# Turning the quantised rows of a ternary feed-forward by transposing DMA instead of by TensorE

### What does this kernel compute?

```python
def _weight_quant(w):
    scale = 1.0 / jnp.clip(jnp.mean(jnp.abs(w)), 1e-05)
    return jnp.clip(jnp.round(w * scale), -1.0, 1.0) / scale

def _act_quant(x):
    scale = 127.0 / jnp.clip(jnp.max(jnp.abs(x), axis=-1, keepdims=True), 1e-05)
    return jnp.clip(jnp.round(x * scale), -128.0, 127.0) / scale

def _bitlinear(x, w):
    return jnp.einsum('bsi,oi->bso', _act_quant(x), _weight_quant(w))

gate = jax.nn.silu(_bitlinear(x, w_gate))      # x: 512 features, layer-normalised
up = _bitlinear(x, w_up)                       # 2048 inner features
return _bitlinear(gate * up, w_down)           # back to 512

x = x + _L0_ffn_ref(_layernorm(x, axis=-1), L0_ffn_w_gate, L0_ffn_w_up, L0_ffn_w_down)
```

### What was edited?

The x rows and the inner rows are turned by transposing DMA from SBUF to SBUF. The turns on TensorE, their PSUM banks and the ScalarE copies go. GpSimd rounds the inner rows in two halves of 1024 features, and each half has a transfer of its own with its own semaphores. The SP queue issues, in the iteration of tile n: a load of x rows, the first half of n, a load of residual rows, the second half of n, the x rows of n+2, and the store of n. The down product waits for each half apart.

```diff
@@ -1205,17 +1205,21 @@
     HALF = KC
 
     g_bank, u_bank = [banks[2], banks[6]], [banks[3], banks[7]]
-    tx_bank, th_bank, d_bank = banks[1][:].bitcast(BF16), [b[:].bitcast(BF16) for b in banks[4:6]], banks[0]
-    TH = IK // 8
+    th_bank, d_bank = [b[:].bitcast(BF16) for b in banks[4:6]], banks[0]
+    HALVES = 2
+    HK = IK // HALVES
 
     sum_bank = banks[7][:, SEQ:]
 
     (const_ready, x_loaded0, x_loaded1, r_loaded0, r_loaded1, stored0, stored1, bn_done, stats_ready, ln_step,
-     xn_ready, xmax_ready, xmax_step, xs_ready, x_round, xq_ready, tx_done, th_done, tx_out, th_out, g_done, silu_done, u_done,
+     xn_ready, xmax_ready, xmax_step, xs_ready, x_round, xq_ready, tx_out0, tx_out1, th_out00, th_out01, th_out10, th_out11,
+     g_done, silu_done, u_done,
      h_done, hmax_step, hpart_ready, hs_ready, hmax_ready, h_round, hq_ready, d_done, out_done) = [sem(n) for n in (
          "const_ready x_loaded0 x_loaded1 r_loaded0 r_loaded1 stored0 stored1 bn_done stats_ready ln_step "
-         "xn_ready xmax_ready xmax_step xs_ready x_round xq_ready tx_done th_done tx_out th_out g_done silu_done u_done "
+         "xn_ready xmax_ready xmax_step xs_ready x_round xq_ready tx_out0 tx_out1 th_out00 th_out01 th_out10 th_out11 "
+         "g_done silu_done u_done "
          "h_done hmax_step hpart_ready hs_ready hmax_ready h_round hq_ready d_done out_done").split()]
+    tx_out, th_out = (tx_out0, tx_out1), ((th_out00, th_out01), (th_out10, th_out11))
     x_loaded, r_loaded, stored = (x_loaded0, x_loaded1), (r_loaded0, r_loaded1), (stored0, stored1)
     first = [Element(0, n, tiles) for n in range(4)]
 
@@ -1280,7 +1284,7 @@
         load_slice(sp, 2, 2)
         load_slice(sp, 2, 3)
 
-    gone = {"x": (xn_ready, tiles), "xn": (xq_ready, tiles), "hidden": (h_round, tiles), "gates": (h_done, tiles * NC),
+    gone = {"x": (xn_ready, tiles), "xn": (xq_ready, tiles), "hidden": (h_round, tiles * HALVES), "gates": (h_done, tiles * NC),
             "gate bank": (silu_done, tiles * NC), "up bank": (h_done, tiles * NC), "all": (out_done, tiles)}
     made = {"rows": stored}
     AHEAD = 10
@@ -1295,9 +1299,22 @@
             wait_apart(sp, stored[el.par], prev.dma())
             sp.dma_start(resb[:, el.par], src).then_inc(r_loaded[el.par], 16)
 
+        def turn_x(el):
+            wait_apart(sp, u_done, (el.n - 1) * NC)
+            wait_apart(sp, xq_ready, el.n + 1)
+            sp.dma_start_transpose(xqT[:, el.par], xq[:, el.par]).then_inc(tx_out[el.par], 16)
+
+        def turn_h(el, half):
+            wait_apart(sp, d_done, el.n - 1)
+            wait_apart(sp, hq_ready, el.n * HALVES + half + 1)
+            sp.dma_start_transpose(hqT[:, el.par, half * HK:(half + 1) * HK],
+                                   hq[:, el.par, half * HK * P:(half + 1) * HK * P]).then_inc(th_out[half][el.par], 16)
+
         sp.wait_ge(prior.made["rows"][1], 16)
         for el in first[2:]:
             load_x(sp, el)
+        turn_x(first[0])
+        turn_x(first[1])
         sp.wait_ge(w_turned, 4 * HALF)
         load_res(first[0])
 
@@ -1306,8 +1323,12 @@
                 beside.sync_beside(sp, el.n)
             if el.has(4):
                 load_x(sp, el.plus(4))
+            turn_h(el, 0)
             if el.has(1):
                 load_res(el.plus(1))
+            turn_h(el, 1)
+            if el.has(2):
+                turn_x(el.plus(2))
             dst = rows(x_out, el)
             wait_apart(sp, out_done, el.n + 1)
             sp.dma_start(dst, resb[:, el.par]).then_inc(stored[el.par], 16)
@@ -1373,18 +1394,22 @@
             nc.gpsimd.tensor_scalar(xn[:, el.par], xn[:, el.par], xmax[:, el.par, 2:3], MAGIC,
                                     ALU.mult, ALU.add).then_inc(x_round, 1)
             wait_apart(pool, x_round, el.n + 1)
-            wait_apart(pool, tx_done, el.n - 1)
+            if not isinstance(el.n, int) or el.n > 1:
+                wait_apart(pool, tx_out[el.par], el.plus(-2).dma())
             nc.gpsimd.tensor_scalar(xq[:, el.par], xn[:, el.par], -MAGIC, 1.0,
                                     ALU.add, ALU.mult).then_inc(xq_ready, 1)
 
         def quantise_h(el):
             wait_apart(pool, hmax_step, el.n * 2 + 2)
-            nc.gpsimd.tensor_scalar(hround[:, el.par], hid[:, el.par], hmax[:, el.par, 2:3], MAGIC,
-                                    ALU.mult, ALU.add).then_inc(h_round, 1)
-            wait_apart(pool, h_round, el.n + 1)
-            wait_apart(pool, th_done, (el.n - 1) * TH)
-            nc.gpsimd.tensor_scalar(hq[:, el.par], hround[:, el.par], -MAGIC, 1.0,
-                                    ALU.add, ALU.mult).then_inc(hq_ready, 1)
+            for half in range(HALVES):
+                cut, n = slice(half * HK * P, (half + 1) * HK * P), el.n * HALVES + half + 1
+                nc.gpsimd.tensor_scalar(hround[:, el.par, cut], hid[:, el.par, cut], hmax[:, el.par, 2:3], MAGIC,
+                                        ALU.mult, ALU.add).then_inc(h_round, 1)
+                wait_apart(pool, h_round, n)
+                if not isinstance(el.n, int) or el.n > 1:
+                    wait_apart(pool, th_out[half][el.par], el.plus(-2).dma())
+                nc.gpsimd.tensor_scalar(hq[:, el.par, cut], hround[:, el.par, cut], -MAGIC, 1.0,
+                                        ALU.add, ALU.mult).then_inc(hq_ready, 1)
 
         quantise_x(first[0])
         rounded(pool, 2, 2)
@@ -1432,11 +1457,6 @@
         integer(act, 2, 0)
         integer(act, 2, 1)
 
-        def turned_x(el):
-            act.wait_ge(tx_done, el.n + 1)
-            nc.scalar.activation(xqT[:, el.par].rearrange("p k n -> p (k n)"), tx_bank[:, 0:DIM],
-                                 ACT.Copy).then_inc(tx_out, 1)
-
         def silus(el, cs):
             for c in cs:
                 act.wait_ge(g_done, el.n * NC + c + 1)
@@ -1446,15 +1466,7 @@
                 nc.scalar.activation(gate[:, c % 4], g_bank[c % 2][:], ACT.Silu, scale=xs[:, el.par, 0:1]) \
                     .then_inc(silu_done, 1)
 
-        def turned_h(el):
-            for m in range(IK // 8):
-                act.wait_ge(th_done, el.n * TH + m + 1)
-                nc.scalar.activation(hqT[:, el.par, 8 * m:8 * m + 8].rearrange("p k n -> p (k n)"),
-                                     th_bank[m][:], ACT.Copy).then_inc(th_out, 1)
-
-        turned_x(first[0])
         silus(first[0], range(NC))
-        turned_x(first[1])
         integer(act, 2, 2)
         integer(act, 2, 3)
 
@@ -1463,11 +1475,8 @@
                 silus(el.plus(1), range(NC - 1))
             if beside and number(el) == tiles - 1:
                 beside.scalar_units(act)
-            turned_h(el)
             if el.has(1):
                 silus(el.plus(1), range(NC - 1, NC))
-            if el.has(2):
-                turned_x(el.plus(2))
             if beside and number(el):
                 beside.scalar_beside(act, el.n)
 
@@ -1540,7 +1549,7 @@
     def vector(dve, beside=None):
         def hidden(el, steady=True):
 
-            wait_for(dve, h_round, el.n - 1)
+            wait_for(dve, h_round, (el.n - 1) * HALVES)
             dve.wait_ge(xs_ready, (el.n + 1) * 2)
             def largest(c):
                 dve.wait_ge(h_done, el.n * NC + c + 1)
@@ -1629,16 +1638,9 @@
     def tensor(pe, beside=None):
         turn(pe, [12, 13, 14, 15])
 
-        def turn_x(el):
-            pe.wait_ge(xq_ready, el.n + 1)
-            wait_for(pe, tx_out, el.n)
-            for k in range(KC):
-                last = nc.tensor.transpose(tx_bank[:, k * P:(k + 1) * P], xq[:, el.par, k * P:(k + 1) * P], ident[:])
-            last.then_inc(tx_done, 1)
-
         def gate_up(el, cs):
             if cs[0] == 0:
-                pe.wait_ge(tx_out, el.n + 1)
+                pe.wait_ge(tx_out[el.par], el.dma())
             for c in cs:
                 for w, bank, done, read in ((wg, g_bank, g_done, silu_done), (wu, u_bank, u_done, h_done)):
                     wait_for(pe, read, el.n * NC + c - 1)
@@ -1647,32 +1649,21 @@
                                                 start=(k == 0), stop=(k == KC - 1))
                     last.then_inc(done, 1)
 
-        def turn_h(el):
-            pe.wait_ge(hq_ready, el.n + 1)
-            wait_for(pe, th_out, el.n * TH)
-            if isinstance(el.n, int) and el.n == 0:
-                pe.wait_ge(w_out, len(turns))
-            for m in range(TH):
-                for k in range(8):
-                    c = (8 * m + k) * P
-                    last = nc.tensor.transpose(th_bank[m][:, k * P:(k + 1) * P], hq[:, el.par, c:c + P], ident[:])
-                last.then_inc(th_done, 1)
-
         def down(el, beside):
             wait_for(pe, out_done, el.n)
             if beside and number(el):
                 beside.tensor_beside(pe, el.n)
-            for m in range(TH):
-                pe.wait_ge(th_out, el.n * TH + m + 1)
-                for k in range(8 * m, 8 * m + 8):
+            if isinstance(el.n, int) and el.n == 0:
```

(9 more changed lines are left out.)

### What did one profiled run look like?

The page is one execution under the profiler, slowest core; times in us unless marked ns, Lnnn a source line. Parts: engine busy times, 40 slices in busy tenths (PEclk is TensorE's granted clock), DMA queues, the critical chain, the costliest instruction groups (busy, mean ns, idle before and its releaser), DMA issues.

```text
span 2071.3 us, 45846 instructions
## 1 busy us (share of the span) xinstructions
PE 1981.2 (96%) x14637; PEld 1520.1 (73%) x14684; DVE 1331.8 (64%) x4065; ACT 1060.1 (51%) x2745; POOL 848.0 (41%) x1437
## 2 busy tenths in 40 slices
PE   5999999999999799999997999999999999999998
PEld 4788888888887544444546788888888876788776
DVE  4777677777776677777773655556565566454475
ACT  3677767767768444444443444454444543222242
POOL 2454545545547555666552222212222213232254
PEclk8999999999999999999998999999999999999999
DMA  5131122122115312222312011211112135332131
GB/s 190 50 123 60 59 99 76 59 70 106 59 56 196 105 62 76 61 75 83 134 57 94 25 60 42 82 41 62 62 41 82 41 113 192 103 102 81 54 129 42
DMA packets 99005, 171.14 MB, mean 83 GB/s; under 512 B 11185, under 2 KB 21425, under 8 KB 98881
## 3 DMA queue, kind: packets, MB, share of 16 engines
q1 hardware_dynamic: 98880, 169.68, 24.2%
HBM read 136.08 MB, written 33.57 MB: 82 GB/s over the span
## 4 chain that ended last, share of the span: by engine, by line
PE 84%; DVE 7%; issue 4%; ACT 3%; POOL 2%; DMA 0%; DVEq 0%; SPq 0%; ACTq 0%; POOLq 0%
PE bank L998 19%; PE bank L987 17%; PE bank L2463 12%; PE bank L1646 9%; PE bank L1055 7%; PE bank L1668 5%; PE bank L1068 4%; PE bank L1038 4%; PE bank L978 2%; PE bank L1658 1%; DVE c_probs L777 1%; POOL b_hround L1382 1%; PE bank L2369 1%; DVE c_pT L786 1%; DVE c_cT L741 0%
## 5 line engine op out<-in xcount | busy, mean ns | idle before, releaser
L490 POOL TENSOR_SCALAR a_probs<-a_probs,a_rinv 128x256 f32<-128x256 f32 x512 | 238.9, 486 | 282.1 <-DVE a_rinv L793 282.1
L600 ACT ACTIVATE a_probs<-a_probs,a_negm 128x256 f32<-128x256 f32 x512 | 254.6, 502 | 116.8 <-DVE a_negm L777 116.1
L490 POOL TENSOR_SCALAR c_probs<-c_probs,c_rinv 128x256 f32<-128x256 f32 x128 | 67.5, 538 | 396.0 <-DVE c_rinv L793 396.0
L777 DVE CUSTOM_DVE_ANT_0 a_probs<-bank,a_mbias 128x256 f32<-128x256 f32 x512 | 191.8, 418 | 6.2 <-PE bank L1038 4.5
L2463 PE MATMUL bank<-m_xnT,m_s 128*128 128x512 f32 x768 | 185.1, 392 | 2.7 <-DVE m_hid L2204 2.7
L1446 ACT ACTIVATE b_gate<-bank,b_xs 128x512 f32<-128x512 f32 x128 | 88.0, 688 | 181.9 <-PE bank L1646 162.6
L786 DVE COPY a_pT<-bank 128x512 f32<-128x512 f32 x128 | 88.3, 690 | 141.8 <-PE bank L1055 141.7
L600 ACT ACTIVATE c_probs<-c_probs,c_negm 128x256 f32<-128x256 f32 x256 | 127.4, 503 | 90.0 <-DVE c_negm L777 90.0
L1055 PE MATMUL bank<-a_ident,a_probs 128*128 128x128 f32 x1024 | 155.8, 275 | 14.1 <-POOL a_probs L490 7.0
L2463 PEld LDWEIGHTS bank<-m_xnT,m_s 128*128 128x128 f32 x768 | 142.9, 188 | 33.6 <-DVE m_hid L2204 3.1
L1055 PEld LDWEIGHTS bank<-a_ident,a_probs 128*128 128x128 f32 x1024 | 122.4, 142 | 31.7 <-issue 10.5
(11 more groups left out here) (285 smaller groups left out, 4576.9 us busy)
## 6 DMA issues: line engine op xcount, KB each, us to landing
m_ew<-in_L_ffn_w_dram SPq DMA_DIRECT2D x24, 512.0 KB, 8.7
a_cbuf<-in_ctx_dram SPq DMA_DIRECT2D x16, 512.0 KB, 6.0
a_xbuf<-in_x_dram SPq DMA_DIRECT2D x16, 512.0 KB, 5.5
a_resb<-in_x_dram SPq DMA_DIRECT2D x16, 512.0 KB, 3.9
x<-a_resb SPq DMA_DIRECT2D x16, 512.0 KB, 2.8
b_xbuf<-x SPq DMA_DIRECT2D x32, 256.0 KB, 2.7
b_resb<-x SPq DMA_DIRECT2D x32, 256.0 KB, 2.7
x<-b_resb SPq DMA_DIRECT2D x32, 256.0 KB, 2.0
```

What stands on the lines that cost most here:

```text
L490: last = nc.gpsimd.tensor_scalar(pr, pr, rinv[:, s, r:r + 1], 0.0, ALU.mult, ALU.add)
L600: nc.scalar.activation(pr, pr, ACT.Exp, bias=negm[:, s, h % 2, t:t + 1], scale=-1.0, accum_out=ssum[:, s, QT * (h % 2) + t:QT * (h % 2) + ...
L777: nc.vector.tensor_tensor_reduce(out=probs[:, s, h % 2, t], in0=s_bank[h][:, t * SEQ:(t + 1) * SEQ], in1=mbias[:, el.par], scale=-sm_scale ...
```

### How fast was the old version?

| what | value |
|---|---|
| time, median of 3 runs (lowest to highest) | 2070.95 us (2068.65 to 2074.74) |
| the profiled execution: its time, its span | 2073.0 us, 2071.3 us |
| mean granted TensorE clock, share of full speed | 0.987 |
| busy share of the span: PE, DVE, ACT, POOL | 96%, 64%, 51%, 41% |
| in the 40 us from 840 to 880 us, inside the ternary stage: PE, DVE, ACT, POOL busy | 39.73, 30.21, 18.12, 24.65 us |
| the same stretch: granted clock, DMA share | 1.00, 0.19 |
| first and last gate weight load of the stage start at | 697.9 us, 1080.5 us |

### Faster or slower?

New time over old: 0.996, so close to no change.

The changed kernel takes 2063.36 us (median of 6 runs, 2062.62 to 2067.29) against 2072.39 us before (6 runs beside it): a ratio of 0.996, 95% interval 0.9946 to 0.9973, 9 us less. The profiled execution's span is 2061.3 us, 10.0 us shorter than before; what follows is read from these two executions, while the medians are 9.0 us apart.

What follows compares the result with a forecast made beforehand. The prediction took TensorE to bound the ternary stage at 11.63 us a tile: 1.2 us of turns leave, a 0.6 us wait for x returns, saving 17 us over 31 tiles less 2 us at the end: 2056 us, range 2028 to 2115.

Steps and rivals of the forecast that it cites:

- TensorE bounds the stage, and 1.2 us of turns leave it: Ternary stage, steady stretch: TensorE sets the 11.63 us tile; removing 0.89 us inner-row and 0.32 us x turns leaves 10.4 us.
- TensorE waits 0.6 us per tile for x, and the halves hide behind that: Before the next tile's gate matmul: x transfer takes 3.1 us against 2.5 us available; inner-row halves, about 4 us, stay hidden.
- 3.1 us was assumed with its wait: Transposing transfer of x rows: estimated from 2.7 us, the slowest plain 256 KB landing, plus 0.4 us.
- the main rival: Transposing x transfer takes about 5 us, every tile waits 2.5 us, 12.9 us a tile, ending near 2110 us; slower had chance 0.38.
- 3.3 us and a price of about 4: Second inner-row half: some 3.3 us left until the down product reaches it, against about 4 us for the halves.
- A tile takes 11.0 to 11.1 us, 17 us saved in 31 tiles: Ternary stage, steady stretch: with the wait for x, each tile saves 0.55 us, 31 times.
- 2 us are lost at the stage's end: End of the ternary stage: the last inner-row halves are exposed, taking 2 us off the 17 us saved.
- The forecast of 15 us less: Whole kernel: 17 us saved over 31 tiles less 2 us at the stage's end, predicted 2056 us.

### Why was the prediction right in its direction, and where its steps failed?

The main cause of the outcome: TensorE gave up 1.2 us of work per tile, and as it then came to the second half of the inner rows before that had landed, a tile got only 0.83 us shorter, 17.0 us by tile 21. Then came three tiles in which the inner rows' transfers stood on the one queue behind 4 MB of the next stage's weights and 512 KB of its context rows; TensorE waited 11.8 us for them, and 9.7 us of the lead over the kernel before were lost. With the loads issued behind the transfers it waited 1.0 us there, and the kernel took 2052.7 us instead of 2063.4 (17.6 us less than the kernel before measured beside it, instead of 9.0); the same move in the kernel before, which has no transposing transfers, left it at 2070.7 us.

- *TensorE bounds the stage, and 1.2 us of turns leave it.* Right. With only the four x turns taken out, a tile took 11.26 us instead of 11.60, and TensorE stayed busy 199 of 200 us.
- *TensorE waits 0.6 us per tile for x, and the halves hide behind that.* This step failed. The x transfer lands 2.5 us after its issue, where 3.1 us was assumed with its wait, and fits; so the main rival, an x transfer of 5 us, falls too. What TensorE waits for is the second half of the inner rows, which lands after 3.4 us: once in two tiles it stands for it, some 0.35 us a tile on average. The prediction gave this half 3.3 us and a price of about 4, and let a wait for x hide the rest that never came; and rounding a half took 2.4 us and not 2.2. Turning the inner rows in one transfer, with the same bytes and the same matmuls, raised the tile from 10.77 to 11.72 us.
- *A tile takes 11.0 to 11.1 us, 17 us saved in 31 tiles.* Too little: 10.77 us, which over 31 tiles at 0.83 us would have been about 26 us.
- *2 us are lost at the stage's end.* Not seen: the changed kernel's lead grew from 10.0 us at the store of tile 30 to 11.5 us at the last store of the stage. The spans differ by 10.0 us, as 1.6 us of that lead were lost much later, between the last store of the third layer (1686.37 us) and the first of the fourth (1764.89 us); why stays open.
- *Missing from the sum:* the next stage's loads, which share the SP queue. The trace of before showed them in the stage, but nothing of TensorE waited on a transfer there then. A half that followed 3 MB of loads took 10.7 us to land, and three tiles took 50.0 us instead of 40.3.

The forecast of 15 us less against the measured 9 thus joins two errors of opposite sign: the steady gain was sized too small by about a third, and the collision was left out. That the two came as near to each other as they did is in part luck.

That the two parts of the change were priced as a sum was a shortcut too. Taken alone, x saved 0.34 us a tile and the inner rows nothing (11.65 us), together 0.83 us: with the inner rows' turns gone, TensorE arrived at the x turn before the x rows were rounded and held the down product behind it. With the x turn moved between the halves of the down product, the inner rows alone gave 10.84 us a tile.

The Trainium skill, "DMA: Bandwidth & Descriptors", section "Two DMAs through the same engine are not ordered", says that within one queue of one DMA engine descriptors start in order. The trace agrees: the half issued at 975.94 us behind 3 MB had hardly any of its packets moved before 984 us, while the loads ran at 386 GB/s, and landed after 10.7 us. With the loads issued behind the transfers the longest landing was 5.6 us, of a half whose loads ahead of it had been issued 6.9 us before.

### What carries over to other kernels?

Work that moves from an engine to a transfer takes on everything that stands ahead of it on the queue: look for bulk loads issued ahead of it, and issue them behind the transfers that an engine waits for. When work leaves an engine that runs in order, the next instruction there comes early, so ask what it waits for and what stands behind it; two parts of a change can be worth nothing apart and something together. A transfer on the path can be worth splitting, so that the consumer starts on the first part and the last part alone is exposed: here halves gave 10.77 us a tile and the whole 11.72.

### What did the runs show of the hardware?

The time from issue to landing grows slowly with size: transposing transfers of 128x512, 128x1024 and 128x2048 bf16 landed 2.5, 3.4 and 4.3 us after issue (medians of 32 to 64; the last in the kernel that turned the inner rows whole). Issuing one of the first two sizes held the SP queue 1.19 to 1.24 us, against 0.33 to 0.36 us for plain ones, and 6.12 us behind 3 MB of loads. The Trainium skill, "Advanced Engine Details and Errata", section "X-Bar Transpose (TRN2)", calls transposing DMAs as fast as regular ones; here a transposing half of 256 KB landed after 3.4 us, beside 2.0 and 3.0 us for plain stores and loads of 256 KB between SBUF and device memory in the same run. Nor was the rate the same: from 987 to 988 us, when nothing but turned rows moved, in packets under 512 B, the DMA engines carried 287 GB/s, and 386 GB/s while the weights moved from 976 to 984 us. The DMA share from 760 to 960 us rose from 0.22 to 0.54 while the rate rose from 67 to 132 GB/s.
